# Layer norm's inverse root on GpSimd and its normalisation on ScalarE, in place of both on VectorE

### What is the reference?

```python
# layer 0: x is the hidden state, ctx the target
scores = einsum('bsd,btd->bst', x, ctx); attn = softmax(scores)
ti = einsum('bst,btd->bsd', attn, ctx)
h = tanh(concat([x, ti]) @ trans_W + trans_b) + x
# layer 1: 16 heads of 32
Q, K, V = heads(h @ Wq.T + bq), heads(ctx @ Wk.T + bk), heads(ctx @ Wv.T + bv)
out = softmax(Q K^T / sqrt(32)) V @ Wo.T + bo
r = h + out
mu = mean(r); var = mean((r - mu)**2)
return (r - mu) * rsqrt(var + 1e-5) * gamma + beta
```

### Which lines change?

For every block but the last, the inverse root of the four tiles is made by GpSimd in nine steps on 128 x 4 values: variance plus epsilon, power -0.5, one Newton round, and a shift of minus mean times root. They stand after GpSimd's softmax normalisation of tile 1. ScalarE then normalises each tile as `Identity(scale * r + shift)`, at places in its own queue around the copies of the transposed probabilities; in the last step all four stand between the exponential of tile 3 and the copy of tile 2. VectorE's root steps and normalisations are gone from its queue, and it waits for ScalarE's normalisations before the next block's first residual sum. The layer norm of the last block itself keeps its steps, under a semaphore of its own.

```diff
@@ -133,7 +129,9 @@
         mx0, den0, rden0 = (sb(n, [P, TILES]) for n in ("mx0", "den0", "rden0"))
         stats = sb("stats", [P, TILES, 6])
         mv = sb("mv", [P, TILES, 2])
-        var_eps, rstd, ysq, std = (sb(n, [P, TILES]) for n in ("var_eps", "rstd", "ysq", "std"))
+        var_eps, rstd, ysq, std, shift, half_var, minus_mean = (
+            sb(n, [P, TILES]) for n in ("var_eps", "rstd", "ysq", "std", "shift", "half_var", "minus_mean"))
+        consts = sb("consts", [P, 5, TILES])
 
         def ps(name, shape):
             return stack.enter_context(nc.psum_tensor(name, shape, F32))
@@ -682,18 +681,25 @@
                     act.wait_ge(r_free[t], st.at(0, 0))
                 act.copy(r[:, t, :], hT_ps[t % 2]).then_inc(hT_copied, PART)
 
+            def normalise(st, d, t):
+                act.wait_ge(root_step, st.at(d, PER_BLOCK))
+                act.activation(r[:, t, :], r[:, t, :], ACT.Identity, bias=shift[:, t:t + 1],
+                               scale=rstd[:, t:t + 1]).then_inc(ln_done, PART)
+
             def deviation(t):
 
                 act.wait_ge(var_made, t + 1)
                 act.activation(std[:, t:t + 1], var_eps[:, t:t + 1], ACT.Sqrt).then_inc(std_done, 1)
 
             def step(st):
-                nxt, nxt2 = st.has_next, st.has_next2
+                prev, nxt, nxt2 = st.has_prev, st.has_next, st.has_next2
                 if st.ends(0):
                     for t in (1, 2):
                         probs_exp_by_head(st, 0, t)
                         probs_T_hi(st, t - 1)
                     probs_exp(st, 0, 3)
+                    for t in range(TILES):
+                        normalise(st, -1, t)
                     for t in (2, 3):
                         probs_T_hi(st, t)
                     for c in range(CHUNKS):
@@ -722,11 +728,19 @@
                 if nxt:
                     tanh(st, 1, 3)
                     h_split(st, 1, 3)
+                if prev:
+                    normalise(st, -1, 0)
                 probs_T_hi(st, 2)
+                if prev:
+                    normalise(st, -1, 1)
                 if nxt:
                     for c in range(3):
                         q_split(st, 1, c)
+                if prev:
+                    normalise(st, -1, 2)
                 probs_T_hi(st, 3)
+                if prev:
+                    normalise(st, -1, 3)
                 if nxt2:
                     x_split(st, 2, (0, 1))
                 if nxt:
@@ -918,6 +932,8 @@
                                   ALU.subtract).then_inc(pT_lo, PART)
 
             def residual_stats(st, t):
+                if t == 0 and st.has_prev:
+                    dve.wait_ge(ln_done, st.at(-1, PER_BLOCK))
                 dve.wait_ge(out_proj, st.at(0, PART * (t + 1)))
                 dve.wait_ge(hT_biased, st.at(0, PART * (t + 1)))
                 dve.tensor_tensor(r[:, t, :], out_bank(st, t), r[:, t, :], ALU.add).then_inc(r_sum, PART)
@@ -926,46 +942,20 @@
                 dve.wait_ge(ln_stats, st.at(0, PART * t + PART // 2))
                 dve.bn_aggr(mv[:, t, :], stats[:, t, :]).then_inc(ln_stats, PART // 2)
 
-            def inverse_root_op(st, d, j):
-
-
-
-
-                if j == 0:
-                    dve.wait_ge(ln_stats, st.at(d, PER_BLOCK))
-                    dve.tensor_scalar(var_eps[:, :], mv[:, :, 1], EPS, None, ALU.add).then_inc(rsqrt_step, 1)
-                    return
-                dve.wait_ge(rsqrt_step, st.at(d, j))
-                if j == 1:
-                    dve.tensor_scalar(rstd[:, :].bitcast(I32), var_eps[:, :].bitcast(I32), -0.5, float(RSQRT_SEED),
-                                      ALU.mult, ALU.add).then_inc(rsqrt_step, 1)
-                elif j % 3 == 2:
-                    dve.scalar_tensor_tensor(out=ysq[:, :], in0=rstd[:, :], scalar=-0.5, in1=rstd[:, :], op0=ALU.mult,
-                                             op1=ALU.mult).then_inc(rsqrt_step, 1)
-                elif j % 3 == 0:
-                    dve.tensor_tensor(ysq[:, :], ysq[:, :], var_eps[:, :], ALU.mult).then_inc(rsqrt_step, 1)
-                else:
-                    dve.scalar_tensor_tensor(out=rstd[:, :], in0=ysq[:, :], scalar=1.5, in1=rstd[:, :], op0=ALU.add,
-                                             op1=ALU.mult).then_inc(rsqrt_step, 1 if j < RSQRT_OPS - 1 else PER_BLOCK - j)
-
-            def normalise(st, d, t):
-                dve.wait_ge(rsqrt_step, st.at(d, PER_BLOCK))
-                dve.tensor_scalar(r[:, t, :], r[:, t, :], mv[:, t, 0:1], rstd[:, t:t + 1], ALU.subtract, ALU.mult).then_inc(ln_done, PART)
-
             def last_root(st, t):
 
                 tile = slice(t, t + 1)
                 dve.wait_ge(std_done, t + 1)
-                dve.reciprocal(rstd[:, tile], std[:, tile]).then_inc(rsqrt_step, 1)
-                dve.wait_ge(rsqrt_step, st.at(0, 4 * t + 1))
+                dve.reciprocal(rstd[:, tile], std[:, tile]).then_inc(last_root_step, 1)
+                dve.wait_ge(last_root_step, 4 * t + 1)
                 dve.scalar_tensor_tensor(out=ysq[:, tile], in0=rstd[:, tile], scalar=-0.5, in1=rstd[:, tile],
-                                         op0=ALU.mult, op1=ALU.mult).then_inc(rsqrt_step, 1)
-                dve.wait_ge(rsqrt_step, st.at(0, 4 * t + 2))
-                dve.tensor_tensor(ysq[:, tile], ysq[:, tile], var_eps[:, tile], ALU.mult).then_inc(rsqrt_step, 1)
-                dve.wait_ge(rsqrt_step, st.at(0, 4 * t + 3))
+                                         op0=ALU.mult, op1=ALU.mult).then_inc(last_root_step, 1)
+                dve.wait_ge(last_root_step, 4 * t + 2)
+                dve.tensor_tensor(ysq[:, tile], ysq[:, tile], var_eps[:, tile], ALU.mult).then_inc(last_root_step, 1)
+                dve.wait_ge(last_root_step, 4 * t + 3)
                 dve.scalar_tensor_tensor(out=rstd[:, tile], in0=ysq[:, tile], scalar=1.5, in1=rstd[:, tile],
-                                         op0=ALU.add, op1=ALU.mult).then_inc(rsqrt_step, 1)
-                dve.wait_ge(rsqrt_step, st.at(0, 4 * t + 4))
+                                         op0=ALU.add, op1=ALU.mult).then_inc(last_root_step, 1)
+                dve.wait_ge(last_root_step, 4 * t + 4)
 
             def last_sum(st, t):
                 residual_stats(st, t)
@@ -976,22 +966,12 @@
 
                 shifted(st, 0, 2)
                 sums(st, 0, 1)
-                for j in range(4):
-                    inverse_root_op(st, -1, j)
                 probs_T_lo(st, 0)
-                inverse_root_op(st, -1, 4)
-                tile_max(st, 0, 3)
-                inverse_root_op(st, -1, 5)
-                tile_shift(st, 0, 3)
-                for j in range(6, RSQRT_OPS):
-                    inverse_root_op(st, -1, j)
-                normalise(st, -1, 0)
+                shifted(st, 0, 3)
                 sums(st, 0, 2)
                 probs_T_lo(st, 1)
                 sums(st, 0, 3)
                 probs_T_lo(st, 2)
-                for t in range(1, TILES):
-                    normalise(st, -1, t)
                 probs_T_lo(st, 3)
                 for c in range(CHUNKS):
                     attended_lo(st, c)
@@ -1015,50 +995,24 @@
                 if not st.has_next:
                     last_step(st)
                     return
-                def root(j):
-                    if st.has_prev:
-                        inverse_root_op(st, -1, j)
-
-                prev, nxt2 = st.has_prev, st.has_next2
+                nxt2 = st.has_next2
                 sums(st, 0, 1)
-                root(0)
                 h_add(st, 1, 0)
-                root(1)
-                tile_max(st, 0, 2)
-                root(2)
-                tile_shift(st, 0, 2)
-                root(3)
+                shifted(st, 0, 2)
                 probs_T_lo(st, 0)
-                root(4)
                 h_add(st, 1, 1)
-                root(5)
                 sums(st, 0, 2)
-                root(6)
                 h_add(st, 1, 2)
-                root(7)
-                tile_max(st, 0, 3)
-                root(8)
-                tile_shift(st, 0, 3)
-                root(9)
+                shifted(st, 0, 3)
                 probs_T_lo(st, 1)
-                root(10)
                 h_add(st, 1, 3)
-                if prev:
-                    normalise(st, -1, 0)
                 h_split_last(st, 1)
                 sums(st, 0, 3)
                 probs_T_lo(st, 2)
-                if prev:
-                    normalise(st, -1, 1)
-                for c in range(2):
+                for c in range(3):
                     q_split(st, 1, c)
-                if prev:
-                    normalise(st, -1, 2)
-                q_split(st, 1, 2)
                 probs_T_lo(st, 3)
                 q_split(st, 1, 3)
-                if prev:
-                    normalise(st, -1, 3)
                 for c in range(CHUNKS):
                     attended_lo(st, c)
                 if nxt2:
@@ -1134,6 +1088,25 @@
```

(38 more changed lines are left out.)

### What did one profiled run look like?

One profiled execution on the slowest core, in us unless ns is written; L12 is line 12 of the kernel. 1 busy time (PEld: TensorE's weight loads), 2 busy tenths in 40 slices (PEclk: granted clock), 3 DMA queues, 4 the chain that ended last, 5 costly groups with the idle time before them and its releaser, 6 DMA issues.

```text
span 516.9 us, 7456 instructions
## 1 busy us (share of the span) xinstructions
PE 469.4 (91%) x2432; PEld 388.8 (75%) x2432; DVE 402.6 (78%) x596; ACT 226.0 (44%) x416; POOL 264.3 (51%) x188
## 2 busy tenths in 40 slices
PE   6999898999999998999899998999899998992790
PEld 6877686888878886888778886888688886882580
DVE  3975578569986999589886999599986998567457
ACT  5554265622563243622553244523462244395230
POOL 1321048525388245934487255933586266535744
PEclk9999999999999999999999999999999999996597
DMA  8996033000032004100033004100122000100202
GB/s 304 317 280 159 19 104 102 21 0 3 21 124 74 8 2 142 41 22 0 20 122 81 0 0 142 44 17 2 41 103 61 1 1 22 61 2 0 81 2 81
DMA packets 36252, 33.92 MB, mean 66 GB/s; under 512 B 22400, under 2 KB 22912, under 8 KB 36224
## 3 DMA queue, kind: packets, MB, share of 16 engines
q1 hardware_dynamic: 36224, 33.57, 21.4%
HBM read 20.98 MB, written 12.58 MB: 65 GB/s over the span
## 4 chain that ended last, share of the span: by engine, by line
PE 45%; DVE 37%; issue 10%; ACT 5%; DMA 1%; DVEq 1%; POOL 0%; ACTq 0%; SPq 0%; POOLq 0%
PE acc L343 16%; PE out_ps L343 12%; PE sc_ps L343 8%; DVE den L910 4%; DVE hf L823 4%; DVE s L893 4%; DVE mx L872 3%; DVE stats L925 3%; DVE r L923 3%; PE acc L379 3%; PE pT_ps L469 2%; ACT hf L630 2%; DVE act_s L827 2%; DVE rstd L948 2%; PE pT_ps L491 2%
## 5 line engine op out<-in xcount | busy, mean ns | idle before, releaser
L1131 POOL TENSOR_TENSOR s<-s,rden 128x1024 f32<-128x1024 f32 x32 | 67.0, 2094 | 74.9 <-DVE rden L912 65.2
L343 PE MATMUL acc<-x_s,w_s 128*128 128x512 f32 x384 | 95.1, 397 | 0.4 <-ACT hf L630 0.4
L343 PE MATMUL out_ps<-wo_s,act_s 128*128 128x512 f32 x360 | 91.7, 401 | 0.0
L343 PEld LDWEIGHTS acc<-x_s,w_s 128*128 128x128 f32 x384 | 70.4, 188 | 15.1 <-ACT hf L630 0.8
L1135 POOL TENSOR_TENSOR r<-r,bcast 128x512 f32<-128x512 f32 x32 | 41.3, 1303 | 70.5 <-ACT r L683 70.5
L343 PEld LDWEIGHTS out_ps<-wo_s,act_s 128*128 128x128 f32 x360 | 65.5, 188 | 13.7
L658 ACT ACTIVATE s<-s 128x1024 f32<-128x1024 f32 x29 | 30.7, 1060 | 70.1 <-DVE s L893 70.1
L343 PE MATMUL out_ps<-act_s,wq_s 128*128 128x512 f32 x192 | 49.4, 400 | 9.2 <-DVE act_s L827 9.2
L1139 POOL TENSOR_TENSOR r<-r,bcast 128x512 f32<-128x512 f32 x31 | 40.0, 1290 | 33.3 <-DVE r L953 29.7
L1125 POOL TENSOR_TENSOR act_s<-hf,act_s 128x512 fp32r<-128x512 f32 x24 | 31.2, 1302 | 41.9 <-ACT act_s L634 41.9
L343 PEld LDWEIGHTS sc_ps<-k_bd,q_s 128*128 128x128 f32 x360 | 46.4, 189 | 7.3 <-DVE s L893 5.5
(11 more groups left out here) (135 smaller groups left out, 804.6 us busy)
## 6 DMA issues: line engine op xcount, KB each, us to landing
xf<-xT SPq DMA_DIRECT2D x8, 1024.0 KB, 5.7
out<-r SPq DMA_DIRECT2D x32, 256.0 KB, 2.0
cw_b<-cw_scr SPq DMA_DIRECT2D x8, 256.0 KB, 4.0
hf<-w SPq DMA_DIRECT2D x1, 1024.0 KB, 6.4
hf<-wkT SPq DMA_DIRECT2D x1, 1024.0 KB, 10.7
r<-w SPq DMA_DIRECT2D x1, 1024.0 KB, 12.2
s<-wqT SPq DMA_DIRECT2D x1, 1024.0 KB, 14.2
cw_scr<-v_bd SPq DMA_DIRECT2D x4, 256.0 KB, 3.7
```

The lines of the kernel that those rows point to most:

```text
L343: mm = pe.matmul(out_ap, stat(a, k), mov(b, k), start=first and k == ks[0] and j == 0, stop=last and k == ks[-1] and j == 2)
L1131: pool.tensor_tensor(p, p, rden[:, t, :].unsqueeze(2).to_broadcast((P, HEADS, KEYS)), ALU.mult).then_inc(p_norm, PART)
```

### What were the times without the change?

| quantity | value |
|---|---|
| median of 3 runs | 519.49 us (517.25 to 519.73) |
| profiled execution, span | 516.9 us |
| TensorE matmul busy | 469.4 us (91%), 2432 instructions |
| VectorE busy | 402.6 us (78%), 596 instructions |
| ScalarE busy | 226.0 us (44%), 416 instructions |
| GpSimd busy | 264.3 us (51%), 188 instructions |
| chain that ended last | TensorE 45%, VectorE 37%, issue 10%, ScalarE 5% |

### What happened to the run time?

New time over old: 0.9641, so faster.

The changed kernel takes 499.95 us (median of 5 runs, 499.07 to 502.53) beside 519.49 us; the ratio is 0.9641, with a 95% interval of 0.9622 to 0.9660, so it is 3.6% or about 18.7 us faster. That lies outside the predicted range of 504 to 514 us, on the fast side.

A forecast was written before the change was run, and what follows sets the result against it. The prediction took TensorE to bound the middle blocks, busy 335.90 of 350 us. It added 10 us there and 2 us in the last block, less 1 us for a new wait, giving 508.5 us, from 504 to 514.

The forecast's parts named there:

- Which waits would go: Middle blocks: TensorE's waits before tile 2's transposes (1.49 us) and in the query products (1.20 us) should both nearly vanish.
- How much of the idle time would come back: Six middle blocks: 2.7 us of TensorE waits in each, capped by 14.1 us idle time, taken as 10 us gain.
- A new wait for 1 us: ScalarE's queue: the copy of tile 3 would newly wait behind a normalisation, charged as a loss of 1 us.
- The last block: Tile 2's transposes idled 4.81 us; 2 us expected back, ScalarE's four normalisations ahead of tile 2's copy taking the rest.
- GpSimd's root: Nine small steps ahead of GpSimd's chunk splits: TensorE would wait only if the root takes over 6.5 us.
- The query products' wait: Middle blocks: query products wait 1.20 us for the last chunk's split, which comes after VectorE's late softmax of tile 3.

### Why was the prediction right in direction and too small?

**The main cause.** VectorE's small root steps were held by GpSimd's instructions, inside a queue that TensorE depends on. A step on 128 x 4 values took about 0.15 us alone and up to 1.87 us when it met GpSimd's softmax scaling, and then it ended with the scaling (243.03 and 243.00 us). Putting such steps back on VectorE as idle work, with the whole change kept, cost 9.9 us (510.71 beside 500.79 us), while as many chained reciprocals at the same places, none longer than 179 ns though many ran beside the same scaling, cost nothing (500.79 us, with the ratio of the changed kernel). So about 10 of the 18.7 us are what the held root steps cost. The rest comes with the normalisations on ScalarE: with these alone moved the kernel took 510.78 us, 8.5 us less than before by its ratio of 0.9836. The parts overlap, for with the root alone moved it took 505.63 us, 13.5 us less (ratio 0.9739).

The Trainium skill bears on this in "SBUF — State Buffer", section "Who interferes with whom": a VectorE instruction with two SBUF inputs contends with a GpSimd instruction that reads SBUF, one with a single input outside the two-port modes does not, and whoever issues first holds the pair for the whole instruction. The traces agree: the steps with two inputs end with GpSimd's instruction (252.49 and 252.47 us), and 70 one-input reciprocals were never held. A single input is not enough to be free, though: the old root's seed, a `tensor_scalar` of one 128 x 4 input, lasted 1.87 us beside the scaling (0.17 us alone), and a normalisation, a `tensor_scalar` of one 128 x 512 input, up to 1.63 us (0.54 us alone). In which mode these two ran, no run shows.

**Which waits would go: right.** The prediction said that two waits of TensorE per block, ahead of tile 2's transposes and inside the query products, would nearly vanish. In the six steps in which a root is made beside them, they went from 5.9 and 7.2 us in all to nothing.

**How much of the idle time would come back: the step that failed.** The prediction took 2.7 us of waits per block from one block, the 14.1 us of recorded idle time as a cap, and 10 us of it as the gain, with no row for that discount. The six steps became 15.8 us shorter (57.30 to 54.67 us each). 13.0 us of that is idle time (14.1 to 1.05 us), so the discount was too large. And the cap was not one: 2.8 us came out of TensorE's recorded busy time (329.72 to 326.96 us for the same work). A stop thus costs more than its recorded idle time: twelve query products broken by the wait took 1.64 + 1.66 = 3.30 us, unbroken they took 3.01 us. Nor was the block it read a mean one: its wait ahead of tile 2's transposes, 1.49 us, was the longest of the six (the others 0.56 to 1.06 us), and the two waits came to 13.1 us in six steps and not to 6 x 2.7 = 16.2 us. That 16.2 us lies near the 15.8 us gained is chance.

**A new wait for 1 us: too pessimistic.** The prediction charged 1 us for a copy of tile 3 behind a normalisation on ScalarE. The changed kernel shows 0.23 us in two blocks ahead of the attention products, 0.5 us in all.

**The last block: right in size, by luck.** The prediction expected 2 us back from the 4.81 us that tile 2's transposes waited for GpSimd's softmax scaling, and 2.5 us came in the last step (46.45 to 43.93 us). But that wait gave back only 0.7 us and still stands at 4.14 us. Another, which the prediction did not name, gave back 1.45 us: the transposes of tile 1 waited 3.09 us for VectorE's low part, ahead of which a root step beside the scaling had lasted 1.80 us, and now wait 1.64 us. TensorE's busy time in the step fell by 0.4 us (33.49 to 33.06), at a granted clock of 0.81 in place of 0.78. Nor did ScalarE's four normalisations take the rest: they ran from 457.56 to 460.58 us, while TensorE's transposes of tile 2 ended at 460.35 us, so they held their copy up by 0.1 us. The scaling of tile 2 starts at 456.42 us, behind VectorE's reciprocal at 456.03 us, which itself waited 1.00 us for ScalarE's exponentials, and behind GpSimd's root, which ended at 456.13 us. With the root alone moved the last step took 43.53 us, with the normalisations alone moved 46.25 us: the gain there is the root's.

**GpSimd's root: right.** It was said to be harmless up to 6.5 us. It takes 3.1 us (238.87 to 241.95 us), of which power is 1.02 us, and in the six steps TensorE never waits for GpSimd's splits.

**The query products' wait: the reason was half right.** The prediction put the wait for the split of the last chunk, VectorE's subtraction that makes its low part, on VectorE's late softmax of tile 3. With GpSimd's gamma and beta moved away from the split, in the kernel before, the split took 0.69 and not 1.62 us and the wait was 0.29 and not 1.20 us: three quarters of it was a collision. Yet that kernel took 518.76 us, no less than before: the third normalisation then met gamma and beta (1.63 us in place of 0.53), the attention products waited 0.43 us, and TensorE's recorded busy time rose by 2.5 us in six steps. So what the normalisations cost is not the price of one collision. Putting them alone back on VectorE cost 4.8 us on one chip (505.63 beside 500.79 us); in the profiled executions 3.8 us of it lie in the six steps, the last step is 0.4 us shorter, and 1.1 us lie ahead of the first step, where TensorE waited 1.56 us for a transfer. Whether the 3.8 us go back to VectorE's own time or to collisions that move about was not parted by a run, and stays open.

### What carries over to other kernels?

Before a small instruction is priced by its mean, look at its least and greatest duration, and at what GpSimd was doing at the time: a step that lasts many times its least and ends together with GpSimd's instruction is held, and moving it freed much more here than its own time. Moving the GpSimd instruction instead gained nothing here, as it then met another VectorE instruction. Where the bound engine has stops, count the gain from step to step, and not by the idle column alone, and read a wait in every step before it is multiplied.

### What did the runs show of the hardware?

Power on GpSimd took 1.02 us for 128 x 4 values, where a product took 0.20 us. The durations of 77 chained reciprocals on VectorE sum to 12.5 us, but its busy time rose by only 5.0 us (341.4 to 346.4 us), as they overlap their neighbours, and the kernel lost no time by them. A VectorE instruction of one 128 x 512 SBUF input with two per-partition scalars (the normalisation) took 0.54 us alone and up to 1.63 us beside GpSimd, so such an instruction is held too. In the kernel before, one that started inside GpSimd's scaling ended 0.28 us behind it (262.25 + 1.34 = 263.59 us beside 261.40 + 1.91 = 263.31 us).
